# Graph layer on one core: where the edge numbers are loaded, when accumulators and one-hots run, and how the last blocks end

## The chip, the cores and the metric

The kernel runs on one core of a Trainium2 chip. The metric is the device time of one execution in microseconds, the median of several. The engines are called as the profile calls them: PE is TensorE's matrix products and PEld its weight loads, DVE is VectorE, ACT is ScalarE, POOL is GpSimd, SP is SyncE. A "q" behind an engine's name (SPq, ACTq, DVEq) is its sequencer, which issues DMAs and handles semaphores.

## What is computed

```python
def _L0_gnn_ref(input, heads, tails, rel, W_self, b_self, W_rel, b_rel):
    h_self = input @ W_self.T + b_self
    H_all = jnp.einsum('rod,nd->rno', W_rel, input) + b_rel[:, None, :]
    msg_to_heads = H_all[rel, tails]
    msg_to_tails = H_all[rel + R, heads]
    agg = segment_sum(msg_to_heads, heads, N) + segment_sum(msg_to_tails, tails, N)
    return jax.nn.relu(h_self + agg)
x = _layernorm(x + _L0_gnn_ref(x, src, dst, edge_type_8, ...), axis=-1)
```

N is 625 nodes of D = 512 features, there are R = 8 relations (16 weight matrices with the two directions), and 20625 edges. x is f32.

## The kernel before

Nodes are cut into NB = 5 blocks of 128 rows, the last of 113; D into KD = 4 chunks of 128. Every f32 operand of a product is split into a high and a low f16 part, and a product is three matmuls (high-high, high-low, low-high). ACT makes the high part, DVE (later POOL) the low part. The program has these stages.

**Start (to about 20 us).** SP issues, in this order, for each k the chunk of x transposed (L273) and of the self weight (L274), then the first relation weight of 1 MB (L275) and b_self (L276). ACT issues two loads of the edge numbers (source, target, type) ahead of anything else (L410), then converts each chunk of x (L418) and weight (L421). DVE runs one in-order queue: x_part(0) is the low part of x's and of the weight's chunk 0 (L591, L594), then it waits for both loads of edge numbers and makes from them, in small dependent steps (L602, L604), the head's block, then x_part(1), x_part(2), more steps (L607, L608), x_part(3), and the key and code of each edge (L610 to L618); then four low parts of the first relation weight (L623) and five accumulators (L634: b_self added to the self product, `acc`). PE makes the self products k by k (L858, L865), where it waits for the parts.

**Seeded groups (about 20 to 172 us).** 50 groups n of 12 matmuls (L840, in two halves of six) compute x times weight for ten of the weights. Group n uses PSUM bank n % 5. ACT puts the bias into the bank first (`seed`, L491, three groups ahead), PE adds the products, ACT evacuates the high part (L518), DVE subtracts to make the low part (L753), and only then is the bank free. In the same groups the edges are sorted into buckets. DVE compares keys with buckets (`one_hot`, L660) for 42 quads q of edge columns, and PE ranks them by a matrix (L901), two products per quad; row 0 of each one-hot is the room that earlier ones have left, written by a memset for the first (L747) and by ACT from the product before for every later one (`take_room`, L499). DVE places edges by rank, PE moves them (L909). At the top of the loop, after all five accumulators, come the first one-hot and its room row; HOT_LEAD more one-hots follow. ACT issues the bias of the next weight (L457) behind a wait for a whole weight's groups, and for the first weight for all five accumulators (`h_t`).

At n = 42 (SORTED_AT) DVE takes the sorted edges out. A unit is one of 40 small adjacency blocks, each one-hots by DVE (`one_hots`, L691 and six of L696), six products on PE (`unit_products`, L878) and two evacuations by ACT (`unit_out`, L479, L481), whose first must be done before the next unit's products. HOT_AT says after which group's subtraction DVE makes which unit's one-hots: units 0 and 1 at n = 42 and 43, units 2 to 6 at n = 45 to 49, where PE makes the products of units 0 to 4 (UNIT_AT). DVE's order within a group is: low part of the next weight (`w_turn`, L623), subtraction (L753), one-hots.

**Relations (about 172 to 444 us).** For each relation PE adds adjacency times H into the five banks (L957): 20 steps s, direction d = s // 10, two steps (six and four matmuls) per block of output rows. Units of the next relation go behind steps 1, 5, 9, 13, 17, and products for the remaining weights into bank 5 (`b_h2`) behind steps 10, 12, ... of the first six relations. Before relation 0 ACT copies the five accumulators into the banks (L525), after the last group and behind unit 4's evacuation; PE waits for each bank's copy before the block's first step (`acc_in`). SP transposes every unit's block by DMA (L295).

**End.** Block m is complete after step 10 + 2 m + 1 of the last relation (`out_mm`). DVE then adds the residual with relu (L792), normalises block m - 1 (L807, L811), takes statistics (L798, L801); ACT takes the root (L558), keeps the bank in `acc` for a further round (L553) and writes the output of blocks 0 to 3 (L565). DVE writes that of block 4 (L814). SP stores each block when it is done (L329), block 4 in two loads out, of 112 rows and one. Rounds beyond the first are run only when a bucket overflows, which it doesn't here.

Of the kernel before, what the change touches and what calls it, by code (L numbers as in the profile page):

```python
# [5 lines left out]
D = 512  # L6
# [8 lines left out]
OUT_ROWS = [(m * P, m, 0, P) for m in range(NB - 1)]  # L15
OUT_ROWS += [((NB - 1) * P, NB - 1, 0, LASTP // 16 * 16),
             ((NB - 1) * P + LASTP // 16 * 16, NB - 1, LASTP // 16 * 16, LASTP)]
# [82 lines left out]
HOT_AT = {SORTED_AT: 0, SORTED_AT + 1: 1} | {n: u + 2 for n, u in UNIT_AT.items()}  # L100
assert SORTED_AT + 1 < min(UNIT_AT)


def build(nc, x, xt, ends, w_self, b_self, w, b, out):
# [7 lines left out]
    with ctx:  # L112
# [13 lines left out]
        def slot_f32(s, parts=P):  # L126
# [59 lines left out]
        stats = sb("stats", [P, NB, 6], f32)  # L186
# [51 lines left out]
        acc_in = sem("acc_in")  # L238
        acc_ev = sem("acc_ev")
# [8 lines left out]
        FIN = [(what, m) for m in range(NB) for what, m in  # L248
               [("y", m)] + ([("rstd", m - 1), ("shift", m - 1)] if m else []) + [("stats", m), ("mv", m)]]
        FIN += [("rstd", NB - 1)]  # L250

# [19 lines left out]
        def _(sp):  # L271
# [12 lines left out]
            with sp.Fori(0, reg) as rnd:  # L284
# [42 lines left out]
                for at, m, low, high in OUT_ROWS:  # L327
                    sp.wait_ge(o_done, rnd * NB + m + 1)
                    sp.dma_start(out[at:at + high - low, :], o[low:high, m, :]).then_inc(out_done, 16)  # L329
# [72 lines left out]
        def _(act):  # L402
# [79 lines left out]

            with act.Fori(0, reg) as rnd:
# [21 lines left out]
                for n in range(SEEDED):  # L505
# [38 lines left out]
                for m in range(NB):  # L544
# [5 lines left out]
                def keep(m):  # L550

                    act.wait_ge(fin_step, fin_at(rnd, "y", m))
                    nc.scalar.activation(acc[:, m, :], bank[m][:, :], ACT.Copy).then_inc(acc_ev, 1)  # L553

                for m in range(NB):
# [5 lines left out]
                    if m:  # L561
                        keep(m - 1)
                    if m < NB - 1:
# [4 lines left out]
                keep(NB - 1)  # L568
# [7 lines left out]
        def _(dve):  # L576
# [11 lines left out]
            def x_part(k):  # L588
# [432 lines left out]
```

## Time and profile before

| | us |
|---|---|
| median of 3 runs | 451.44 (451.34 to 452.12) |
| the profiled execution | 451.37 |
| its span | 449.5 |

| engine | busy us | share of the span | instructions |
|---|---|---|---|
| PE | 437.9 | 97% | 2350 |
| DVE | 278.7 | 62% | 718 |
| ACT | 194.6 | 43% | 418 |
| POOL | 75.5 | 17% | 72 |

The granted clock of TensorE is 0.996 of full speed over the span. The difference between time and span, 1.9 us, lies before and after the first and last recorded instruction. An engine's share is a mean over all stages: DVE is at nine tenths and more of most slices up to about 170 us and at two to five tenths of them afterwards. A line of the timeline gives start, duration, engine, line, operation and tiles, and in brackets how long the engine was idle before it and whom it waited for. The end of a matmul is modelled, and consecutive instructions of an engine overlap by up to a tenth of a microsecond, so the start of the next one is the better measure.

### The profile page before, as it was taken

To read this page: it belongs to the slowest core of one execution; us is meant where nothing else is said; L and a number is where in the kernel's file an instruction comes from. 1 tells how busy PE (TensorE), PEld (TensorE's weight loads), DVE (VectorE), ACT (ScalarE), POOL (GpSimd) and SP (SyncE) were. 2 spreads that over 40 slices of the span, in tenths; PEclk is the share of its full clock that TensorE was granted. 3 is DMA by queue.
4 is the path that set the end of the run, shared out by engine and by line. 5 is a ranking of instruction groups with operands and counts; after the bars stand their busy time and mean duration, and the time that the engine had idled before them with its cause. 6 is when DMAs were issued, how large, how long until landed. Compare 5 with 4: busy or idle time off the path is not lost.

```text
span 449.5 us, 7997 instructions
## 1 busy us (share of the span) xinstructions
PE 437.9 (97%) x2350; PEld 220.6 (49%) x2350; DVE 278.7 (62%) x718; ACT 194.6 (43%) x418; POOL 75.5 (17%) x72
## 2 busy tenths in 40 slices
PE   8999999999999998999999999999999999999994
PEld 5455555555555454544544545454554454545441
DVE  4989999999999997443455425554344443443025
ACT  5576667666766455242242134224224213412205
POOL 4000000000000000144044134215405313420000
PEclk9999999999999999999999999999999999999998
DMA  8703321332033056104112311410411110193103
GB/s 284 278 23 118 119 94 25 117 118 94 26 118 120 15 137 148 31 15 132 32 22 52 113 20 38 122 29 15 131 29 28 39 29 15 38 126 48 29 1 115
DMA packets 34603, 34.63 MB, mean 77 GB/s; under 512 B 27695, under 2 KB 27820, under 8 KB 32398
## 3 DMA queue, kind: packets, MB, share of 16 engines
q1 hardware_dynamic: 31972, 29.57, 25.0%
q10 hardware_dynamic: 2602, 4.71, 3.5%
q8 instruction: 14, 0.23, 0.2%
q14 instruction: 15, 0.12, 0.1%
HBM read 26.43 MB, written 1.28 MB: 62 GB/s over the span
## 4 chain that ended last, share of the span: by engine, by line
PE 90%; DVE 4%; DMA 2%; ACT 1%; issue 1%; SPq 1%; ACTq 0%; DVEq 0%
PE bank L840 43%; PE bank L957 38%; PE bank L878 5%; PE bank L901 2%; PE bank L909 2%; DMA Hb<-in_xt_dram 2%; DVE whl L623 1%; DVE acc L634 1%; DVE oh L696 1%; DVE Hb L753 0%; SPq L274 0%; SPq L273 0%; ACT Hb L518 0%; ACT Hb L479 0%; DVE XT L591 0%
## 5 line engine op out<-in xcount | busy, mean ns | idle before, releaser
L840 PE MATMUL bank<-whl,XT 128*128 128x512 f16 x960 | 224.5, 379 | 0.5 <-DVE whl L623 0.5
L957 PE MATMUL bank<-Hb 128*128 (+1 forms) x800 | 183.4, 379 | 1.8 <-ACT bank L525 1.8
L840 PEld LDWEIGHTS bank<-whl,XT 128*128 128x128 f16 x960 | 91.6, 97 | 98.6 <-issue 1.0
L957 PEld LDWEIGHTS bank<-Hb 128*128 128x128 f16 x800 | 77.9, 98 | 87.9 <-issue 2.0
L691 DVE TENSOR_TENSOR oh<-iota,edges 128x768 f16<-128x768 f16 x40 | 38.2, 956 | 68.6 <-PE bank L878 68.4
L384 POOL TENSOR_TENSOR whl<-wf,whl 128x512 f16<-128x512 f32 x24 | 28.1, 1170 | 243.7 <-ACT whl L451 243.7
L696 DVE TENSOR_SCALAR oh<-iota,edges 128x210 f16<-128x210 f16 x240 | 67.0, 349 | 0.0
L473 ACT ACTIVATE Hb<-t 128x512 f32 x30 | 18.9, 630 | 93.7 <-DVE t L649 93.7
L649 DVE SCALAR_TENSOR_TENSOR t<-bias,bank 128x512 f32<-128x512 f32 x30 | 20.6, 687 | 61.0 <-PE bank L840 61.0
L374 POOL TENSOR_TENSOR Hb<-t,Hb 128x512 f32 x30 | 42.6, 1422 | 79.3 <-ACT Hb L473 79.3
L479 ACT ACTIVATE Hb<-bank 128x420 f16<-128x420 f32 x40 | 20.6, 515 | 78.3 <-PE bank L878 78.3
L518 ACT ACTIVATE Hb<-bank 128x512 f16<-128x512 f32 x50 | 29.8, 597 | 42.7 <-PE bank L840 42.7
L683 DVE TENSOR_SCALAR oh<-iota_mark,rank,code_i 126x128 f16<-126x128 f16 x165 | 40.4, 308 | 0.1
L753 DVE TENSOR_TENSOR Hb<-bank,Hb 128x512 f16<-128x512 f32 x50 | 34.5, 689 | 6.6 <-ACT Hb L518 6.3
L491 ACT ACTIVATE bank<-bias 128x512 f32<-128x512 f32 x50 | 29.1, 582 | 8.8 <-DVE Hb L753 5.8
L623 DVE SCALAR_TENSOR_TENSOR whl<-wf,whl 128x512 f16<-128x512 f32 x44 | 29.8, 683 | 0.2 <-DVE code_i L618 0.2
L499 ACT ACTIVATE Hb<-bank 1x240 f16<-1x240 f32 x82 | 28.3, 345 | 3.3 <-PE bank L901 3.2
L878 PE MATMUL bank<-oh 128*128 128x210 f16 x240 | 28.5, 253 | 0.4 <-ACT Hb L481 0.4
L413 ACT ACTIVATE whl<-wf 128x512 f16<-128x512 f32 x44 | 26.8, 615 | 2.2 <-DMA wf<-in_w_dram 2.2
L878 PEld LDWEIGHTS bank<-oh 128*128 128x128 f16 x240 | 22.4, 98 | 10.1 <-ACT Hb L481 0.9
L672 DVE TENSOR_REDUCE rank<-bank 126x4 f32<-126x480 f32 (+1 forms) x42 | 26.9, 641 | 0.0
L901 PE MATMUL bank<-Hb,before_m 126*128 126x240 f16 x83 | 22.2, 268 | 0.8 <-DVE Hb L747 0.8
(75 smaller groups left out, 176.6 us busy)
## 6 DMA issues: line engine op xcount, KB each, us to landing
wf<-in_w_dram SPq DMA_DIRECT2D x17, 1024.0 KB, 4.8
bias<-in_b_dram ACTq DMA_DIRECT2D x17, 256.0 KB, 3.2
Hb<-in_xt_dram SPq DMA_DIRECT2D x4, 320.0 KB, 5.7
wf<-in_w_self_dram SPq DMA_DIRECT2D x4, 256.0 KB, 6.3
Hb<-in_x_dram SPq DMA_DIRECT2D x1, 1024.0 KB
out_dram<-Hb SPq DMA_DIRECT2D x4, 256.0 KB
Hb<-Hb SPq DMA_TRANSPOSE x40, 2.6
Hb<-in_b_self_dram SPq DMA_DIRECT2D x1, 256.0 KB, 9.7
```

Source lines behind the costliest of these rows:

```text
L374: nc.gpsimd.tensor_tensor(Hb[:, ds(slot, 1), m, 1, :].rearrange("p a d -> p (a d)"), t[:, gg % 2, :], Hb[:, ds(slot, 1), m, 0, :].rearrang ...
L491: nc.scalar.activation(bank[n % NB][:, :], bias[:, n // NB % 2, :], ACT.Copy, scale=H_SCALE)\
L518: nc.scalar.activation(Hb[:, n // NB, n % NB, 0, :], bank[n % NB][:, :], ACT.Copy).then_inc(h_hi, 1)
L623: v.scalar_tensor_tensor(whl[:, slot, 1, k * D:(k + 1) * D], wf[:, slot, k * D:(k + 1) * D], W_SCALE, whl[:, slot, 0, k * D:(k + 1) * D], ...
L683: last = v.tensor_scalar(placed[:, j % (RING * QUAD), :], iota_mark[0:ROWS, :], rank[:, j:j + 1], code[:, j:j + 1], ALU.is_equal, ALU.mult)
L691: v.tensor_tensor(ohh[:, par, :, :], iota1[:, 0:P].unsqueeze(1).to_broadcast([P, T, P]), edges[:, 0, ds(u_local * T, T)].unsqueeze(2).to_b ...
L696: last = v.tensor_scalar(oht[:, par, j, :], iota1[:, 0:TW], edges[:, 1, ds(c, 1)], None, ALU.is_equal)
L753: v.tensor_tensor(Hb[:, n // NB, n % NB, 1, :], bank[n % NB][:, :], Hb[:, n // NB, n % NB, 0, :], ALU.subtract).then_inc(h_t, 1)
L840: last = nc.tensor.matmul(dest[:, :], XT[:, k, xh, m * P:(m + 1) * P], whl[:, wslot, wh, k * D:(k + 1) * D], start=(k, xh, wh) == mm[0] an ...
L878: last = nc.tensor.matmul(b_a[ts // 2][:, ts % 2 * TW:(ts % 2 + 1) * TW], ohh[:, up, j, :], oht[:, up, j, :], start=j % CAP_T == 0, stop=j ...
L901: nc.tensor.matmul(bank[rank_bank(q)][:, a * PW:(a + 1) * PW], before_m[0:ROWS, :], hot[:, q, a * PW:(a + 1) * PW], start=True, stop=True) ...
L957: last = nc.tensor.matmul(bank[nb][:, :], lhs[:, kb, nb * P:(nb + 1) * P], Hb[:, ds(slot + d, 1), kb, hl, :].rearrange("p a d -> p (a d)") ...
```

## The change

Five edits in one:

1. ACT issues the two loads of edge numbers right behind the conversion of x's chunk 0. DVE's x_part is cut in two (`x_low`, `w_self_low`), and x's chunk 1 gets its low part ahead of the wait for the edge numbers; the weight's chunk 1 follows the first four steps.
2. The first one-hot and its room row (`first_hot`) go between accumulators 2 and 3, and for a next round to the end of the loop.
3. The copy of accumulator m into its bank (`take_acc`) goes into the seeded groups, one group behind the group that last used the bank; the fifth follows the last group, ahead of unit 4's evacuation.
4. SORTED_AT stays at 42, and the one-hots of units 0 and 1 go to n = 43 and 44.
5. The blocks end in the order 4, 0, 1, 2, 3 (ENDS). The last is made in two halves of 256 columns, the upper half in `b_h2`, into which ACT copies what the bank holds after step 7; residual and statistics are taken by halves, the aggregate over both. DVE writes the output of block 3, whose store is one load out of 128 rows.

The diff, cut to its core:

```diff
+ENDS = [NB - 1] + list(range(NB - 1))
+LAST = ENDS[-1]
+HALF = D // 2
...
-HOT_AT = {SORTED_AT: 0, SORTED_AT + 1: 1} | {n: u + 2 for n, u in UNIT_AT.items()}
+HOT_AT = {SORTED_AT + 1: 0, SORTED_AT + 2: 1} | {n: u + 2 for n, u in UNIT_AT.items()}
...
             nc.scalar.activation(sd[:, 0:1], zero_f[:, :], ACT.Sqrt).then_inc(sd_first, 1)
-            for low, high in ((0, EVEN_EP), (EVEN_EP, EP)):
-                act.dma_start(ends_i[low + 1:high + 1, :, :], ends[low:high, :, :]).then_inc(ends_in, 16)
...
                     .then_inc(x_hi, 1)
+                if k == 0:
+                    for low, high in ((0, EVEN_EP), (EVEN_EP, EP)):
+                        act.dma_start(ends_i[low + 1:high + 1, :, :], ends[low:high, :, :]).then_inc(ends_in, 16)
                 act.wait_ge(ws_in[k], 16)
...
+            def take_acc(rnd, m):
+
+                act.wait_ge(h_t, rnd * GPR + SEEDED + m + 1)
+                nc.scalar.activation(bank[m][:, :], acc[:, m, :], ACT.Copy).then_inc(acc_in, 1)
...
                         take_room(2 * n + 2)
+                    if n > SEEDED - NB:
+                        take_acc(rnd, n - 1 - (SEEDED - NB))
+                take_acc(rnd, NB - 1)
                 unit_out(rnd * UPR + NB - 1, NB - 1, 0)
-                for m in range(NB):
-                    act.wait_ge(h_t, rnd * GPR + SEEDED + m + 1)
-                    nc.scalar.activation(bank[m][:, :], acc[:, m, :], ACT.Copy).then_inc(acc_in, 1)
...
-            x_part(0)
+            x_low(0)
+            w_self_low(0)
+            x_low(1)
             dve.wait_ge(ends_in, 32)
...
-            x_part(1)
-            x_part(2)
+            w_self_low(1)
+            x_low(2)
+            w_self_low(2)
...
+            def first_hot(rnd):
+
+                dve.wait_ge(key_done, rnd + 1)
+                one_hot(rnd, 0)
+                dve.wait_ge(hot_done, rnd * QUADS + 1)
+                v.memset(hot[0:1, 0, 0:PW], ROOM).then_inc(room_done, 1)
+
             dve.wait_ge(bself_in, 16)
             for m in range(NB):
+                if m == SEED_LEAD:
+                    dve.wait_ge(const_done, 5)
+                    first_hot(0)
                 dve.wait_ge(h_mm, m + 1)
...
-                for m in range(NB):
+                for i, m in enumerate(ENDS[:-1]):
                     residual(m)
-                    if m:
-                        normalise(m - 1)
+                    if i:
+                        normalise(ENDS[i - 1])
                     statistics(m)
-                normalise(NB - 1)
+
+                residual(LAST, 0, HALF)
+                normalise(ENDS[-2])
+                fin("y0", LAST)
+                v.bn_stats(stats[:, NB - 1, :], y[:, LAST, 0:HALF]).then_inc(fin_step, 1)
+                residual(LAST, HALF, D)
+                fin("y", LAST)
+                v.bn_stats(stats[:, NB, :], y[:, LAST, HALF:D]).then_inc(fin_step, 1)
+                fin("stats", LAST)
+                gate(dve)
+                v.bn_aggr(mv[:, LAST, :], stats[:, NB - 1:NB + 1, :].rearrange("p s w -> p (s w)"))\
+                    .then_inc(fin_step, 1)
+                normalise(LAST)
...
                 dve.wait_ge(round_step, rnd * 4 + 4)
+                first_hot(rnd + 1)
...
+                        if d and not build_next:
+                            nb = ENDS[nb]
                         lhs = (AT, A)[d][par]
+                        if d and not build_next and nb == LAST:
+
+                            low = s % 2 * HALF
+                            dest = b_h2[:, 0:HALF] if low else bank[nb][:, 0:HALF]
+                            pe.wait_ge(half_in, rnd + 1)
+                            for kb in range(NB):
+                                for hl in range(2):
+                                    last = nc.tensor.matmul(
+                                        dest, lhs[:, kb, nb * P:(nb + 1) * P],
+                                        Hb[:, ds(slot + d, 1), kb, hl, low:low + HALF]
+                                        .rearrange("p a d -> p (a d)"),
+                                        start=False, stop=(kb, hl) == (NB - 1, 1), skip_group_check=True)
+                            last.then_inc(out_mm, 1)
+                            continue
```

## Rows read from the trace of the kernel before

**Rows 1.** The page, part 1: engine, busy us, share of the span, instructions
```profile
PE 437.9 (97%) x2350; PEld 220.6 (49%) x2350; DVE 278.7 (62%) x718; ACT 194.6 (43%) x418; POOL 75.5 (17%) x72
```

**Rows 2.** Waits of PE, whole span: line, whom it waited for, us, times, longest
```profile
PE bank L957 <- ACT bank L525: 1.8, 1, 1.8
...
PE bank L901 <- DVE Hb L747: 0.8, 1, 0.8
PE bank L840 <- DVE whl L623: 0.5, 1, 0.5
PE bank L878 <- ACT Hb L481: 0.4, 1, 0.4
```

**Rows 3.** Timeline, 0 to 22 us: start, duration, engine, line, operation
```profile
1.11 1.12 ACTq L410 DMA_DIRECT2D ends_i<-in_ends_dram  x2
...
4.43 0.74 ACT L418 ACTIVATE XT<-Hb 128x640 f16<-128x640 f32 x1 [1.96 <-DMA Hb<-in_xt_dram]
...
7.20 0.24 DVE L602 TENSOR_SCALAR hb_f<-ends_i 126x165 f32<-126x165 int32 x1
...
8.58 0.82 DVE L591 SCALAR_TENSOR_TENSOR XT<-Hb,XT 128x640 f16<-128x640 f32 x1
...
9.92 0.82 DVE L591 SCALAR_TENSOR_TENSOR XT<-Hb,XT 128x640 f16<-128x640 f32 x1
```

**Rows 4.** Timeline, 19 to 32 us, around the first rank product
```profile
21.16 0.35 ACTq L457 DMA_DIRECT2D bias<-in_b_dram  x1
21.55 0.26 DVE L747 MEMSET Hb<- 1x240 f16 x1
21.63 0.60 ACT L491 ACTIVATE bank<-bias 128x512 f32<-128x512 f32 x1 [0.49 <-DVE acc L634]
...
21.95 0.27 PE L901 MATMUL bank<-Hb,before_m 126*128 126x240 f16 x1 [0.82 <-DVE Hb L747]
...
22.34 0.36 ACT L499 ACTIVATE Hb<-bank 1x240 f16<-1x240 f32 x1
```

**Rows 5.** Chain, 0 to 60; then DMA of 5 to 5.5; issues of 8.2 to 8.3
```profile
3.63 6.95 DMA Hb<-in_xt_dram
...
q10 hardware_dynamic: 4, 0.00, 1.9%
...
bias<-in_b_dram ACTq DMA_DIRECT2D x1, 256.0 KB, 6.4
```

**Rows 6.** Timeline, 150 to 182 us, from the sorted edges to relation 0
```profile
152.80 0.96 DVE L691 TENSOR_TENSOR oh<-iota,edges 128x768 f16<-128x768 f16 x1
...
154.79 0.68 DVE L623 SCALAR_TENSOR_TENSOR whl<-wf,whl 128x512 f16<-128x512 f32 x1
...
172.03 0.51 ACT L479 ACTIVATE Hb<-bank 128x420 f16<-128x420 f32 x1
172.31 0.67 DVE L753 TENSOR_TENSOR Hb<-bank,Hb 128x512 f16<-128x512 f32 x1
...
172.66 2.69 ACT L525 ACTIVATE bank<-acc 128x512 f32<-128x512 f32 x5
...
173.80 2.33 PE L957 MATMUL bank<-Hb 128*128 x10 [1.75 <-ACT bank L525]
```

**Rows 7.** Chain, 395 to 460 (start, us, what); then timeline, 432 to 450
```profile
399.80 0.55 PE bank L878 x6
400.35 4.32 PE bank L957 x20
...
443.66 0.69 DVE L792 SCALAR_TENSOR_TENSOR Hb<-bank,Hb 113x512 f32<-113x512 f32 x1 [0.23 <-PE bank L957]
...
444.55 0.69 DVE L798 BATCH_NORM_STATS2 stats<-Hb 113x6 f32<-113x512 f32 x1
...
446.22 0.55 DVE L814 TENSOR_SCALAR Hb<-Hb,mv,rstd 113x512 f32<-113x512 f32 x1
...
446.79 0.66 SPq L329 DMA_DIRECT2D out_dram<-Hb  x2
```

More of the change, by code:

```diff
@@ L13 @@
 LASTP = N - (NB - 1) * P
-OUT_ROWS = [(m * P, m, 0, P) for m in range(NB - 1)]
-OUT_ROWS += [((NB - 1) * P, NB - 1, 0, LASTP // 16 * 16),
-             ((NB - 1) * P + LASTP // 16 * 16, NB - 1, LASTP // 16 * 16, LASTP)]
+ENDS = [NB - 1] + list(range(NB - 1))
+LAST = ENDS[-1]
+HALF = D // 2
+OUT_ROWS = [((NB - 1) * P, NB - 1, 0, LASTP // 16 * 16),
+            ((NB - 1) * P + LASTP // 16 * 16, NB - 1, LASTP // 16 * 16, LASTP)]
+OUT_ROWS += [(m * P, m, 0, P) for m in range(NB - 1)]
 OUTS = len(OUT_ROWS)
@@ L245, in build @@
         o_done = sem("o_done")
-        FIN = [(what, m) for m in range(NB) for what, m in
-               [("y", m)] + ([("rstd", m - 1), ("shift", m - 1)] if m else []) + [("stats", m), ("mv", m)]]
-        FIN += [("rstd", NB - 1)]
+        FIN = []
+        for i, m in enumerate(ENDS[:-1]):
+            FIN += [("y", m)] + ([("rstd", ENDS[i - 1]), ("shift", ENDS[i - 1])] if i else [])
+            FIN += [("stats", m), ("mv", m)]
+        FIN += [("y0", LAST), ("rstd", ENDS[-2]), ("shift", ENDS[-2]), ("stats0", LAST),
+                ("y", LAST), ("stats", LAST), ("mv", LAST), ("rstd", LAST)]
         def fin_at(rnd, what, m):
@@ L543, in _ @@
                 act.wait_ge(xn_in, rnd * 32 + 32)
-                for m in range(NB):
+                for m in ENDS:
                     rows = P if m < NB - 1 else LASTP
@@ L552, in keep @@
                     act.wait_ge(fin_step, fin_at(rnd, "y", m))
-                    nc.scalar.activation(acc[:, m, :], bank[m][:, :], ACT.Copy).then_inc(acc_ev, 1)
-                for m in range(NB):
+                    if m != LAST:
+                        nc.scalar.activation(acc[:, m, :], bank[m][:, :], ACT.Copy).then_inc(acc_ev, 1)
+                        return
+                    nc.scalar.activation(acc[:, m, 0:HALF], bank[m][:, 0:HALF], ACT.Copy)
+                    nc.scalar.activation(acc[:, m, HALF:D], b_h2[:, 0:HALF], ACT.Copy).then_inc(acc_ev, 1)
+                act.wait_ge(half_mm, rnd + 1)
+                nc.scalar.activation(b_h2[:, 0:HALF], bank[LAST][:, HALF:D], ACT.Copy).then_inc(half_in, 1)
+                for i, m in enumerate(ENDS):
                     rows = P if m < NB - 1 else LASTP
@@ L786, in fin, with residual @@
                     dve.wait_ge(fin_step, fin_at(rnd, what, m))
-                def residual(m):
+                def residual(m, low=0, high=D):
                     rows = P if m < NB - 1 else LASTP
-                    dve.wait_ge(xs_done, rnd * NB + m + 1)
-                    dve.wait_ge(out_mm, rnd * NB + m + 1)
-                    v.scalar_tensor_tensor(y[0:rows, m, :], bank[m][0:rows, :], 0.0, xs[0:rows, m, :],
-                                           ALU.max, ALU.add).then_inc(fin_step, 1)
+                    ended = ENDS.index(m) + (m == LAST and low > 0)
+                    dve.wait_ge(xs_done, rnd * NB + ENDS.index(m) + 1)
+                    dve.wait_ge(out_mm, rnd * (NB + 1) + ended + 1)
+                    products = b_h2[:, 0:HALF] if m == LAST and low else bank[m][0:rows, low:high]
+                    v.scalar_tensor_tensor(y[0:rows, m, low:high], products, 0.0,
+                                           xs[0:rows, m, low:high], ALU.max, ALU.add).then_inc(fin_step, 1)
                 def statistics(m):
@@ L963, in relation @@
                             last.then_inc(out_mm, 1)
+                        if not build_next and s == LAST * 2 + 1:
+                            last.then_inc(half_mm, 1)
                         if what == "a" and build_next:
```

51 lines of the change are left out of this document (25 added, 26 removed).

## The prediction

> **What bounds the kernel now.** I read the page's busy shares first, then TensorE's waits, then the chain at both ends. TensorE (PE) is busy 437.9 of 449.5 us [rows 1], so an edit counts only if it removes an idle time of PE, lengthens PE's stream, or moves the tail behind the last product. The waits of PE name all there is to win inside the stream [rows 2]: 1.8 us before relation 0's products (L957), for ScalarE's copies of the accumulators (L525); 0.8 us at the first rank product (L901), for VectorE's room row (L747); 0.5 us in the seeded groups, for a weight's low part (L623); 0.4 us at a unit's products (L878), for ScalarE's L481. Then I read what each of these waits is fed by. At the start VectorE is the feeder: from 7.2 us on it goes from one instruction to the next [rows 3] until the room row at 21.55 [rows 4]. What lengthens VectorE's queue there is paid in full, though PE looks busy meanwhile.
>
> The drawn idle is a little short of the true one: 20 products follow one another in 4.32 us [rows 7], 10 in 2.16, while the 10 from 173.80 are drawn as 2.33 [rows 6]. A wait's real length is the drawn one plus about 0.15.
>
> **Edge numbers behind x's first chunk.** Before, ScalarE issues both loads of the edge numbers at 1.11, and the first x chunk is converted from 4.43 on [rows 3]. The edge numbers' last packets run after 5.0 [rows 5]; with them out of the way I take x's chunk to land at 4.0 (bounds 3.6 and 4.4) and PE to start about half a microsecond sooner. ScalarE's sequencer issues the loads (1.12 us for both) while the conversion runs, so they cost that engine nothing. PE's earlier start is worth nothing by itself, since VectorE ends the stage.
>
> VectorE's queue is reordered: low part of x0, of w0, of x1, then the wait for both loads of edge numbers, four steps of 1.38 us together (7.20 to 8.58), w1's low part (0.6), then x2's low part. Before, x2's low part starts at 9.92 [rows 3]. Now it starts at E + 1.98, E being the landing of the second load. All of VectorE behind it moves by D = E - 7.94. Queued behind this wait are all the low parts PE needs for k = 1 to 3, the key, four low parts of the first relation weight, the accumulators and the first one-hot. If E were 7.5 or less, x1's arrival would bound it and D would be -0.4.
>
> E is nowhere in this trace; it is bounded by loads issued earlier and later. The edge numbers themselves took from 1.11 to a little over 5.0, say 4.4 [rows 3, 5]: issued at 4.0 they land at 8.4. That was with nearly empty queues. At 4.0 SP has issued seven of its ten loads, and one has landed. The x chunk issued by SP at 3.63 lands 6.95 later; the bias issued by ScalarE at 8.26, on the same queue as the edge numbers, lands 6.4 later [rows 5], and it is no larger than they are. 4.0 + 6.4 is 10.4. The second load goes out half a microsecond after the first: 10.9 for the late bound. I take E = 10.1, near the bias's row, because the backlog at 4.0 is like that at 8.26 and not like that at 1.11; a little under it, because the 1 MB weight is issued only at 4.9. D = **+2.15 us** (bounds 0.4 and 3.0). VectorE is late by this, and PE pays it in one or more idles between 11 and 24 us.
>
> The Trainium skill (DMA: Bandwidth & Descriptors, "Queues, rings and completion order") says that each DMA engine takes turns between the queues that have work. By that the edge numbers get half the rate at once whatever SP has outstanding. The bias's 6.4 us for 256 KB does not look like that, but it is one row; what the rule would give is the second rival below.
>
> **First one-hot and room row ahead of the accumulators 3 and 4.** This removes PE's 0.8 at L901: the room row would be there at about 20.6 on the old clock, before PE asks. But the step (the one-hot follows accumulator 4, which is done just before L457's 21.16, and the room row ends at 21.81: 0.6 to 0.7 us [rows 4]) now stands before accumulator 4, and ScalarE's bias load (L457) waits for all five accumulators. Behind that load ScalarE has the seed of bank 3 and the second room row (L499), which PE's second rank product needs. Old clock: accumulator 4 done 0.7 later, bias issue 21.86 to 22.20, seed 22.32 (as 21.63 follows 21.16), second room row 22.84 to 23.20, rank product 23.3. Before, the seed ran at 21.63, the second room row at 22.34, and PE reached that product at about 23.36 without a wait (21.95 plus 0.11 plus six products at 0.216). So the wait moves from the first to the second rank product: gain 0.05, not 0.8. Bounds: 0 and 0.8.
>
> **Units one group later.** Now the one-hots of unit 0 (from 152.80, two microseconds) stand before the low part of the weight's last quarter (154.79), for which PE waits at group 45 [rows 2, 6]. Moved behind it, that low part runs at 152.80 and the 0.5 goes. The bias issue and seed behind that group's subtraction come 2 us sooner too, so unit 0 is evacuated before PE asks, and the 0.4 at L878 goes. With the 0.15 each: **-1.2**. Unit 1's one-hots would end at about 158.6, unit 1's products then start at about 160.7: not late.
>
> **Accumulators loaded one by one.** Four copies (0.6 each) fall into ScalarE's idle time between groups, the fifth waits for the last group's subtraction. The 1.8 (true 1.9) goes. What is late next: unit 4's evacuation now stands behind the fifth copy, which waits for L753. That ran 172.31 to 172.98; VectorE's queue there is dense, and by the reordering 0.97 of it comes sooner (the stall-free order starts L753 at 171.34). Fifth copy 172.1, evacuation to 173.35 (it took 0.75 before the copies began at 172.66 [rows 6]). PE, without the waits, starts relation 0 at 173.80 - 1.2 - 1.9 = 170.7 and wants unit 4 after ten products, at 172.86. New wait: 0.5. Net -1.4. Together with the part above **-2.6 us** (bounds -3.1 without that new wait, and -1.6 if the evacuation is a microsecond later). Unit 4's transposed block is needed only 8 steps later.
>
> **The end.** The blocks end in the order 4, 0, 1, 2, 3, the last in two halves of 256 columns. PE: 20 products of 256 for 10 of 512. Six of 210 columns take 0.55 [rows 7], 0.09 each with a weight load of 98 ns beside them; by columns 256 is 0.11, and 20 of them 2.2 against 2.16: +0.02. The copy of the upper half on ScalarE has the time from the block's seventh step on and hides.
>
> The Trainium skill (TensorE: Matmul & The Clock Gate, "What overlaps and what doesn't") says that a weight load overlaps running products only at another row group. By this, ten more loads of 98 ns would cost 1 us. Six products with their loads in 0.55 speak against it.
>
> Tail, from the last product's end T = 443.57. VectorE before: 0.69 residual from 443.66, two small steps, statistics from 444.55, output step 446.22 to 446.77, loads out from 446.79 [rows 7]; that is T + 3.2. Now block 2's statistics hold VectorE to T - 0.13, so the first half's residual is not done under the products but at T. Then: residual half 0.34, rstd and shift 0.28, statistics half 0.34, residual half 0.42, statistics half 0.46, gap 0.16, makes the aggregate at T + 1.9 against T + 1.83. (Halves are estimated at 0.42 by 0.69 for 512 less its column part.) Halving gains nothing: each half pays its fixed part, +0.05. The store gains: one load out instead of two saves one issue of about 0.3, and 128 rows instead of 112 give back a tenth. Tail: **-0.2 us** (bounds +0.3 and -0.8). The next round's one-hot, now at the end of VectorE's program, takes 0.7 under the store's 2.7.
>
> **Sum**, on the profiled execution's own 451.37 (span 449.5 and 1.9 around it; the median is 0.07 more): 451.37 + 2.15 - 0.05 - 2.6 - 0.2 = 450.7.
>
> **Rivals.**
> (1) *The edge numbers come late, much as computed*, E between 9.6 and 10.9: D 1.7 to 3.0, time 450.2 to 451.5. For: the rows of 6.4 and 6.95. My forecast, chance 0.52.
> (2) *They share the engines at once*, E about 8.4: D 0.45, and 449.0 (448.6 to 450.1). This is what the skill's rule named above would do. For: the edge numbers' own 4.4. Against: the bias. Chance 0.22.
> (3) *Slower*: the second load goes out behind SP's 1 MB weight issued at 4.9. It then lands between 10.9 and the bias's 14.7 [rows 5], say 12.3; D is 4.4 and the time 452.9. It decides once x's chunk lands no sooner than now (4.43), so that ScalarE's second issue falls behind 4.9, and the kernel is slower from E = 11.8 on. For: my 4.0 is an estimate with 0.4 of margin. Chance 0.16.
> (4) *The change doesn't do what it says in the middle*: the wait for the accumulators comes back whole as a wait for unit 4, with 1.2 of the 2.6 left; 451.5 to 452. Chance 0.10.
>
> **How the numbers follow.** 0.2% (0.9 us) is about what a measurement of this kernel can tell from no change: faster is under 450.5, slower over 452.3. Faster: rival 2 and four tenths of case 1, 0.42. Slower: rival 3 and a little of 4, 0.19. Same: 0.39. The range goes from inside rival 2 to inside rival 3: 448.9 to 452.6. The forecast's own is 450.2 to 451.5.
>
> **What would show it.** VectorE's first edge step at 10.1 with over 2 us of idle before it (under 8.5 for rival 2, over 11.8 for 3). PE starts half a microsecond sooner but idles 2 us more before 24 us. L901's wait is on ScalarE's L499 copy, not on the room row. No wait on L623; one of about 0.5 on L481 in place of 1.8 on the accumulators. Output step starts at T + 2.7. I am wrong if the edge numbers land before 8.5, or if VectorE was not what ended the start.

## The result and the profile after

| | median us | executions | ratio to before, 95% interval |
|---|---|---|---|
| before | 451.44 | 9 | |
| changed | 452.98 | 9 | 1.0026 (1.0017 to 1.0035) |

The change makes the kernel 1.5 us slower, where I had forecast 0.7 us faster, 450.7 (448.9 to 452.6). The profiled execution took 453.19 us, its span is 451.2: 1.6 more than before's (451.17 against 449.54).

The page of the changed kernel, the engines' busy time of part 1 and the shares of the chain that ended last (part 4):

```profile
PE 439.2 (97%) x2360; PEld 221.8 (49%) x2360; DVE 279.6 (62%) x722; ACT 195.2 (43%) x420; POOL 75.7 (17%) x72
...
PE 86%; DVE 8%; DMA 2%; issue 2%; ACT 1%; ACTq 0%; DVEq 0%
```

The waits of PE in the changed kernel, over the whole span:

```profile
PE bank L909 <- DVE whl L621: 3.2, 1, 3.2
PE bank L901 <- DVE zeros L603: 1.2, 1, 1.2
PE bank L952 <- ACT Hb L515: 0.8, 1, 0.8
PE bank L929 <- ACT Hb L492: 0.3, 1, 0.3
PE bank L909 <- ACT whl L432: 0.2, 1, 0.2
```

None of the four waits of [rows 2] is left. 0.8 at L952 (L901 before) is now on ScalarE's room row, L515 (L499 before); 1.8 for the accumulators and 0.4 at the second unit have become 0.3 at unit 5, which waits for unit 4's evacuation (L492); the weight's 0.5 is gone. The 1.2 at L901 is the wait ahead of the warm-up products, which the kernel before has too; L901 there was another line. New is a wait of 3.2 in the start, for the low part of the self weight's chunk 1. The start of the timeline says why (compare [rows 3]):

```profile
3.80 0.74 ACT L426 ACTIVATE XT<-Hb 128x640 f16<-128x640 f32 x1 [1.33 <-DMA Hb<-in_xt_dram]
3.81 1.09 ACTq L430 DMA_DIRECT2D ends_i<-in_ends_dram  x2
...
5.63 5.57 PE L909 MATMUL bank<-whl,XT 128*128 128x512 f16 x25 [0.25 <-ACT whl L432]
...
10.99 0.74 ACT L426 ACTIVATE XT<-Hb 128x640 f16<-128x640 f32 x1 [0.75 <-DMA Hb<-in_xt_dram]
12.22 0.25 DVE L631 TENSOR_SCALAR hb_f<-ends_i 126x165 f32<-126x165 int32 x1 [4.36 <-DMA ends_i<-in_ends_dram]
12.42 0.63 ACT L432 ACTIVATE whl<-wf 128x512 f16<-128x512 f32 x1 [0.69 <-DMA wf<-in_w_self_dram]
...
14.21 0.82 DVE L615 SCALAR_TENSOR_TENSOR XT<-Hb,XT 128x640 f16<-128x640 f32 x1
...
14.44 6.16 PE L909 MATMUL bank<-whl,XT 128*128 128x512 f16 x20 [3.23 <-DVE whl L621]
```

x's chunk lands at 3.8 and the first product starts at 5.63, a microsecond sooner than before. But the edge numbers, issued at 3.81, are there only at 12.2; VectorE stands idle for 4.4 us in front of them, and x2's low part starts at 14.21 instead of 9.92: 4.3 us late.

What VectorE is late by arrives at the second rank product (timeline of the changed kernel around it, compare [rows 4]):

```profile
25.07 0.27 PE L952 MATMUL bank<-Hb,before_m 126*128 126x240 f16 x1
...
26.07 0.35 ACTq L468 DMA_DIRECT2D bias<-in_b_dram  x1
26.54 0.60 ACT L507 ACTIVATE bank<-bias 128x512 f32<-128x512 f32 x1 [1.13 <-DVE acc L684]
...
27.08 0.34 ACT L515 ACTIVATE Hb<-bank 1x240 f16<-1x240 f32 x1
...
27.48 0.28 PE L952 MATMUL bank<-Hb,before_m 126*128 126x240 f16 x1 [0.84 <-ACT Hb L515]
```

The first rank product, at 25.07, no longer waits. The second came at 23.36 before and comes at 27.48 now: +4.1. The middle (timeline of the changed kernel, compare [rows 6]):

```profile
174.78 2.32 PE L1024 MATMUL bank<-Hb 128*128 x10
174.92 0.60 ACT L497 ACTIVATE bank<-acc 128x512 f32<-128x512 f32 x1
175.36 0.68 DVE L789 TENSOR_TENSOR Hb<-bank,Hb 128x512 f16<-128x512 f32 x1
...
176.07 0.60 ACT L497 ACTIVATE bank<-acc 128x512 f32<-128x512 f32 x1 [0.56 <-DVE Hb L789]
...
177.01 0.34 ACT L492 ACTIVATE Hb<-bank 128x210 f16<-128x210 f32 x1
...
177.40 0.72 PE L929 MATMUL bank<-oh 128*128 128x210 f16 x6 [0.31 <-ACT Hb L492]
```

Unit 5 starts at 177.40. Before, it came after ten products from 173.80, at 175.97. PE was 4.12 late at 27.48 and is 1.43 late here: the middle has given back 2.7. From unit 5 to the end of the span it is 273.8 us against 273.6. So the account closes: +4.1 in the start, -2.7 in the middle, +0.2 at the end is 1.6, the span's difference.

### The profile page after: what moved, and what is told of

It reads as the page before. It is cut to its first block, busy times and chain, and to the rows that moved or that the text cites. A ratio compares the mean times of both kernels' runs of the same rounds, so it can differ in the third digit from the quotient of the medians.

```text
span 451.2 us, 8026 instructions
## 1 busy us (share of the span) xinstructions
PE 439.2 (97%) x2360; PEld 221.8 (49%) x2360; DVE 279.6 (62%) x722; ACT 195.2 (43%) x420; POOL 75.7 (17%) x72
## 3 DMA queue, kind: packets, MB, share of 16 engines
HBM read 26.43 MB, written 1.28 MB: 61 GB/s over the span
## 4 chain that ended last, share of the span: by engine, by line
PE 86%; DVE 8%; DMA 2%; issue 2%; ACT 1%; ACTq 0%; DVEq 0%
PE bank L891 41%; PE bank L1024 37%; PE bank L929 4%; PE bank L952 2%; PE bank L960 2%; DMA ends_i<-in_ends_dram 2%; DVE oh L736 1%; DVE oh L731 1%; DVE Hb L789 1%; DVE whl L654 1%; DMA Hb<-in_xt_dram 1%; DVE acc L684 1%; DVE whl L621 0%; DVE XT L615 0%; DVE hb_f L633 0%
## 5 line engine op out<-in xcount | busy, mean ns | idle before, releaser
L1024 PE MATMUL bank<-Hb 128*128 (+1 forms) x790 | 181.2, 379 | 0.0
L1024 PEld LDWEIGHTS bank<-Hb 128*128 128x128 f16 x790 | 76.9, 98 | 84.8
L515 ACT ACTIVATE Hb<-bank 1x240 f16<-1x240 f32 x82 | 28.3, 345 | 3.2 <-PE bank L952 3.2
L952 PE MATMUL bank<-Hb,before_m 126*128 126x240 f16 x83 | 22.2, 268 | 0.8 <-ACT Hb L515 0.8
```

What stands on the lines that cost most here:

```text
L952: nc.tensor.matmul(bank[rank_bank(q)][:, a * PW:(a + 1) * PW], before_m[0:ROWS, :], hot[:, q, a * PW:(a + 1) * PW], start=True, stop=True) ...
L1024: last = nc.tensor.matmul(bank[nb][:, :], lhs[:, kb, nb * P:(nb + 1) * P], Hb[:, ds(slot + d, 1), kb, hl, :].rearrange("p a d -> p (a d)") ...
```

## Experiments

**1. The four parts apart.** The first edit alone, the change without the first edit, the order of VectorE's low parts alone, and the two edits of the middle alone.

edges_only is the kernel before with both pieces of the first diff, order_only with its second piece alone:

```diff
-            for low, high in ((0, EVEN_EP), (EVEN_EP, EP)):
-                act.dma_start(ends_i[low + 1:high + 1, :, :], ends[low:high, :, :]).then_inc(ends_in, 16)
...
+                if k == 0:
+                    for low, high in ((0, EVEN_EP), (EVEN_EP, EP)):
+                        act.dma_start(ends_i[low + 1:high + 1, :, :], ends[low:high, :, :]).then_inc(ends_in, 16)
...
-            x_part(0)
+            x_low(0)
+            w_self_low(0)
+            x_low(1)
...
-            x_part(1)
+            w_self_low(1)
```

without_edges is the changed kernel with both pieces undone. middle_only is the kernel before with the accumulators taken one by one and the units a group on:

```diff
+                    if n > SEEDED - NB:
+                        take_acc(rnd, n - 1 - (SEEDED - NB))
+                take_acc(rnd, NB - 1)
-HOT_AT = {SORTED_AT: 0, SORTED_AT + 1: 1} | ...
+HOT_AT = {SORTED_AT + 1: 0, SORTED_AT + 2: 1} | ...
```

> The kernel before with the first edit alone: ACT issues the edge numbers behind x's first chunk, and VectorE's low parts are in the new order. Theory (the late landing of the edge numbers holds all of VectorE and is paid in full): VectorE's first edge step starts at about 12.2 us as in the changed kernel, x2's low part 4.3 us later than before, second rank product at 27.6, time 451.4 + 4.3 = 455.7. Rival (PE had slack in the start, and part of the 4.1 us seen in the changed kernel comes from the first one-hot's new place): 453 to 454.5.

> The changed kernel with the first edit undone: edge numbers loaded at 1.1 us, low parts in the old order; one-hot, accumulators, units and end as changed. Theory: the start is as before to 0.2 us, the middle gives 2.6, the end costs 0.2: 448.9. Rival (the seeded groups or the relations lose something when PE runs closer to VectorE, which the late start of the changed kernel hid): 450 to 451.4.

> The kernel before with VectorE's new order of the low parts alone, the loads of the edge numbers stay ahead of everything. Theory (the order costs nothing, the landing does): first edge step within 1 us of before's 7.2, time 451.2 to 451.6. Rival (the order delays w1's and x2's low parts by four steps, 1.4 us, and PE pays): 452.5.

> The kernel before with the accumulators loaded one by one and the units' one-hots a group on, nothing else. Theory: no wait on L623, none at unit 1, and in place of 1.8 us for the accumulators one of 0.3 to 0.5 for unit 4's evacuation; 451.4 - 2.6 = 448.8. Rival (the two edits' gain overlaps with the start's lateness in the changed kernel and is smaller alone): 449.8 or more.

| | median us | before beside it | ratio, 95% interval |
|---|---|---|---|
| edges_only | 455.65 | 451.58 | 1.0087 (1.0074 to 1.0100) |
| without_edges | 448.97 | 451.58 | 0.9943 (0.9930 to 0.9955) |
| order_only | 451.82 | 451.58 | 1.0005 (0.9996 to 1.0014) |
| middle_only | 448.87 | 451.58 | 0.9942 (0.9929 to 0.9955) |

The four times came within 0.3 us of the theory. Two things missed it a little: in edges_only the first edge step stood at 11.8 for 12.2 in the profiled execution, one of its fastest, and order_only's median is 0.2 above the range given for it, with the first edge step at 8.28, 1.1 behind the old one instead of within 1. The first edit costs 4.1 us, and it is the load's new place, not VectorE's order. The middle alone gives 2.7. Without the first edit the change is worth 2.6 us. The rivals, by which parts hide one another, are out.

VectorE in order_only, first edge step: with the load in its old place and the order new, it has no drawn wait in front of it.

```profile
8.28 0.24 DVE L607 TENSOR_SCALAR hb_f<-ends_i 126x165 f32<-126x165 int32 x1
```

**2. What the edge numbers wait for.** Four kernels, each the changed one with one thing different: SP holds its third x chunk (sp_holds) or its fourth (sp_holds_later) back until ScalarE has issued the edge numbers; SP holds the 1 MB weight and b_self until they have landed (weight_held); SP issues them itself behind its first two loads (edges_on_sp).

`ends_sent` is a semaphore that ScalarE raises behind its two issues. In sp_holds (in sp_holds_later with k == 3):

```diff
             for k in range(KD):
+                if k == 2:
+                    sp.wait_ge(ends_sent, 1)
                 sp.dma_start(x_stage[:, k, :], xt[:, k, :]).then_inc(x_in[k], 16)
...
                         act.dma_start(ends_i[low + 1:high + 1, :, :], ends[low:high, :, :]).then_inc(ends_in, 16)
+                    act.sem_inc(ends_sent, 1)
```

In weight_held, then in edges_on_sp:

```diff
+            sp.wait_ge(ends_in, 32)
             sp.dma_start(wf[:, 0, :], w[0, :, :]).then_inc(w_in[0], 16)
```

```diff
                 sp.dma_start(wf[:, 1, k * D:(k + 1) * D], w_self[:, k * D:(k + 1) * D]).then_inc(ws_in[k], 16)
+                if k == 0:
+                    for low, high in ((0, EVEN_EP), (EVEN_EP, EP)):
+                        sp.dma_start(ends_i[low + 1:high + 1, :, :], ends[low:high, :, :]).then_inc(ends_in, 16)
```

> The changed kernel, but SP issues its third x chunk and what follows only when ScalarE has issued the edge numbers: what SP has outstanding at that moment is four loads instead of seven to nine, and every load is otherwise the same. Theory (the edge numbers' loads wait behind the loads that SP issued before them): first packets by 6.5 us instead of 8.2, first edge step at 8.0 to 9.2 us instead of 12.2, time 449.2 to 450.2. Rival (loads on ScalarE's queue are served slowly while the engines are busy, whatever stands before them): first edge step at 11 or later, time over 451.8.

> The changed kernel, but SP holds its 1 MB weight and b_self until the edge numbers have landed. Theory (the loads issued before the edge numbers hold them, the 1 MB behind only slows the last packets): the first packet of the edge numbers stays near 8.2 us, the first edge step comes at 10 to 11 us instead of 12.2, time 451.2 to 452.2. Rival (my slower case as I wrote it: the second load stands behind the 1 MB weight, and without it lands by 9.5): time under 450.7.

> The changed kernel, but the two loads of the edge numbers are issued by SP, right behind the first x chunk and the first weight chunk, instead of by ScalarE. Same bytes, same VectorE order. Theory (what decides is how much stands before them at the issue: here two loads): first edge step at 7 to 8 us, and with the first product as early as in the changed kernel the start is no later than before; time 448.6 to 449.3. Rival (the edge numbers' packets are slow for their own shape, so that they also hold x's second chunk): first edge step at 9 or later, time over 450.

> As the run in which SP holds its third x chunk back until ScalarE has issued the edge numbers, but it is the fourth x chunk that is held: six loads of SP stand before them instead of four. Theory (the edge numbers wait for the loads issued before them, in proportion): first packet between the 5.3 us of that run and the 8.2 of the changed kernel, first edge step at 9 to 10.3 us instead of 7.7 and 12.2, time 449.8 to 451.2. Rival (it is the number of loads issued after them that slows them, or all or nothing): 449.2 as in that run, or 452.9 as in the changed kernel.

The packets of ScalarE's queue (q10), by windows of half a microsecond. Changed kernel, 8 to 8.5 us (queue, packets, MB, share of 16 engines):

```profile
q10 hardware_dynamic: 2, 0.00, 5.2%
```

sp_holds, 5 to 5.5 and 6.5 to 7:

```profile
q10 hardware_dynamic: 18, 0.04, 19.1%
...
q10 hardware_dynamic: 14, 0.02, 10.1%
```

weight_held, 7.5 to 8:

```profile
q10 hardware_dynamic: 3, 0.01, 3.0%
```

sp_holds_later, 7 to 7.5:

```profile
q10 hardware_dynamic: 7, 0.01, 12.1%
```

So the first packets run at 8.15 in the changed kernel, 4.3 us after the issue, at 7.8 with the big weight held back, at 7.2 with the last two self loads held, and at 5.3 with the last four held. The first edge step of the last three (VectorE's timeline), in the order sp_holds, sp_holds_later, weight_held:

```profile
7.69 0.25 DVE L635 TENSOR_SCALAR hb_f<-ends_i 126x165 f32<-126x165 int32 x1
```

```profile
10.74 0.25 DVE L635 TENSOR_SCALAR hb_f<-ends_i 126x165 f32<-126x165 int32 x1 [3.13 <-DMA ends_i<-in_ends_dram]
```

```profile
11.92 0.25 DVE L632 TENSOR_SCALAR hb_f<-ends_i 126x165 f32<-126x165 int32 x1 [3.15 <-DMA ends_i<-in_ends_dram]
```

And edges_on_sp. SP issues x's second chunk at 2.69 there, behind the edge numbers, and at 1.73 in the changed kernel; the chunk's low part comes at 8.07 instead of 7.04, and the first edge step right behind it, without a wait for the edge numbers:

```profile
8.07 0.83 DVE L615 SCALAR_TENSOR_TENSOR XT<-Hb,XT 128x640 f16<-128x640 f32 x1 [1.64 <-ACT XT L429]
...
8.81 0.24 DVE L631 TENSOR_SCALAR hb_f<-ends_i 126x165 f32<-126x165 int32 x1
```

The profiled executions of the six kernels that share the middle and the end of the changed one:

| kernel | SP's loads issued ahead of them | first edge step | x2's low part | second rank product | time of this execution | median |
|---|---|---|---|---|---|---|
| without_edges | 1, and 2 at the second load, issued at 1.1 | 6.88 | 10.06 | 23.34 | 449.00 | 448.97 |
| sp_holds | 4 | 7.69 | 10.19 | 23.47 | 448.92 | 449.24 |
| edges_on_sp | 2, same queue | 8.81 | 10.80 | 24.07 | 449.58 | 449.76 |
| sp_holds_later | 6 | 10.74 | 12.73 | 26.00 | 451.44 | 452.37 |
| weight_held | 7, and 8 at the second load | 11.92 | 13.92 | 27.19 | 452.83 | 452.87 |
| changed | 7, and 8 at the second load | 12.22 | 14.21 | 27.48 | 453.19 | 452.98 |

The fifth column less the fourth is 13.27 or 13.28 in each: whatever delays x2's low part delays PE's stream by the same. The other half of the formula, x2's low part 1.98 behind the edge step, holds to 0.02 in the last four rows. In sp_holds the distance is 2.50, because x2's chunk is itself held back and VectorE waits for it; without_edges has the old order.

As for E, the delay goes with the loads that stand ahead of the edge numbers: 3.8 us from issue to landing with four, 6.6 with six, 8.4 with seven and eight. It isn't due to the 1 MB behind them. Holding that back brought 0.3 us, where my slower rival needs at least 2.7 (landing by 9.5). It missed the theory as well, which had the step at 10 to 11 and 451.2 to 452.2: the 1 MB hardly slows the last packets either. The rival of sp_holds, that ScalarE's queue is slow as such, is out.

How the delay grows between four loads and seven is not settled. sp_holds_later lies between its neighbours in its profile, but the step was at 10.7 against 9 to 10.3 expected, and that execution is one of its two fastest. Its median of 452.37 missed my 451.2 by a microsecond and is within 0.6 of the changed kernel's, nearly what the rival of all or nothing had. Most of its executions had later edge numbers than the profiled one, if the formula holds for them too; they were not profiled. edges_on_sp fell between its theory and its rival: 8.8 us for the edge step and 449.76, instead of 7 to 8 and at most 449.3. What it pays is SP's issue of the edge numbers, by which x's second chunk is issued a microsecond later. No place behind x's first chunk beat the old one.

**3. The first one-hot.** Alone, and with ScalarE's bias load moved behind the second room row.

hot_only is the kernel before with the first of these, hot_bias_later with both:

```diff
+                if m == SEED_LEAD:
+                    dve.wait_ge(const_done, 5)
+                    first_hot(0)
```

```diff
-                    w_high(rnd, G, gg, scaled=False, bias_k=0)
+                    w_high(rnd, G, gg, scaled=False, bias_k=0 if n else KD)
...
                         take_room(2 * n + 1)
+                    if n == 0:
+                        act.wait_ge(h_t, NB * (rnd * SINGLES + 1))
+                        act.dma_start(bias[:, 1, :], b[1:2, :].to_broadcast([P, D])).then_inc(b_in[1], 16)
```

> The kernel before with the first one-hot and its room row moved ahead of accumulators 3 and 4, nothing else. Theory (the wait moves to the second rank product, behind ScalarE's bias load that waits for all five accumulators): no wait on the room row, one of 0.8 us on L499, time 451.3 to 451.5. Rival (the move takes its 0.8 us): 450.6.

> As the one before, but ScalarE's first bias load in the loop, with its wait for the five accumulators, goes behind the second room row. Theory: with that queue entry out of the way neither rank product waits, 451.4 - 0.85 = 450.6. Rival (VectorE itself is late for the second rank product, or the bias comes too late for its first seed): 451.2 to 451.6.

hot_only: 451.72 beside 451.73, ratio 0.9996 (0.9987 to 1.0006). hot_bias_later: 450.78, but with four of its twelve executions at 452.3 to 452.7 and one at 454.0, so the ratio is 0.9996 (0.9979 to 1.0013). That median is 0.2 above the 450.6 expected, but the interval holds no gain as well as one of 0.9. The profile shows where the wait went. Second rank product in hot_only, then in hot_bias_later:

```profile
23.72 0.28 PE L907 MATMUL bank<-Hb,before_m 126*128 126x240 f16 x1 [0.86 <-ACT Hb L499]
```

```profile
22.58 0.27 PE L910 MATMUL bank<-Hb,before_m 126*128 126x240 f16 x1
```

The wait is there with the bias load in front, and gone without. From x2's low part to this product it is 13.44 us in the kernel before, 13.28 in hot_only and 12.45 in hot_bias_later: the move alone is worth 0.16, and 1.0 with the bias load out of the way.

**4. End and units alone.** tail_only is the kernel before with the new order of blocks and the two halves; units_only has the new HOT_AT line alone.

> The kernel before with the new end alone: block order 4, 0, 1, 2, 3 and the last block in two halves. What the changed kernel's profile says: from the last product's end to the end of the span 6.2 us instead of 6.0, time 451.6 to 451.8. Rival (my prediction: -0.2): 451.2 to 451.3.

> The kernel before with the one-hots of units 0 and 1 one group later, nothing else. Theory: the waits on L623 and at unit 1 go, 451.5 - 1.2 = 450.3, and the wait for the accumulators stays as long as it was. Rival (what PE gains there it waits longer for the accumulators, whose copies are tied to VectorE's last subtraction): 451 or more.

tail_only: 451.64 beside 451.55, ratio 0.9999 (0.9989 to 1.0009), an interval of 0.45 us to either side, in which both the +0.2 and the rival's -0.2 lie. units_only: 450.45, ratio 0.9975 (0.9963 to 0.9988), 1.1 us for 1.2 expected, from seven executions in two groups, 449.9 to 450.5 and 451.0 to 451.4. In its profile, from the upper group, the accumulators' wait is the only one left in the stream; the 1.3 stands in front of the first self product:

```profile
PE bank L957 <- ACT bank L525: 1.7, 1, 1.7
PE bank L858 <- ACT whl L421: 1.3, 1, 1.3
```

**5. A version that beats both.** The middle's two edits, the one-hot with the bias load behind, and unit 4's evacuation ahead of the fifth accumulator; then with 56 warm-up products for 40 (best_warm), and with the first edit as in sp_holds (best_held).

best is middle_only and hot_bias_later together with the first of these, best_warm is best with the second:

```diff
-                take_acc(rnd, NB - 1)
                 unit_out(rnd * UPR + NB - 1, NB - 1, 0)
+                take_acc(rnd, NB - 1)
```

```diff
-WARM_UP = 40
+WARM_UP = 56
```

> One-hot ahead of the accumulators with the bias load behind the second room row, accumulators one by one, units a group on, and unit 4's evacuation ahead of the fifth accumulator's copy; edge numbers, VectorE's order of low parts and the end as in the kernel before. Theory: 451.5 - 2.7 - 0.9 - 0.4 (the wait for unit 4) = 447.5, and no wait of PE between 20 us and the end. Rival (the fifth copy is then late for its bank, or the gains hide one another): 448.2 or more.

> The best version so far with 56 warm-up products instead of 40. Its six executions lay in two groups, 447.0 to 447.2 and 449.2 to 449.6, and in the profiled one of the second group the first self products, begun 1.3 us after the last warm-up product, ran at 0.43 us each instead of 0.22. Theory (with the gap closed they run at full rate in every execution): all between 446.9 and 447.5. Rival (the gap is not what decides): two groups again, or all later by the added products, 448 or more.

> The best version so far, 40 warm-up products, and the first edit of the change with SP's third x chunk held back until the edge numbers are issued. Theory: the first self product starts at 5.8, right behind the warm-up, so there is one group of times; the start is 0.3 us later than with the edge numbers first (as 449.24 stands to 448.97), 447.2 to 447.7. Rival (the half rate comes whatever the gap): two groups, 449 and more in some.

| | median us | all | ratio, 95% interval |
|---|---|---|---|
| best | 448.20 | 447.01, 447.23, 447.24, 449.17, 449.50, 449.64 | 0.9921 (0.9901 to 0.9941) |
| best_warm | 447.63 | 447.17, 447.54, 447.72, 448.05 | 0.9906 (0.9891 to 0.9921) |
| best_held | 447.96 | 447.74 to 448.08, one 450.87 | 0.9929 (0.9907 to 0.9951) |

In best no wait of PE is left between 20 us and the end. The lower three of its times are as expected (447.5), the upper three are not, and the median is the rival's 448.2. Its profile, from the upper group, shows where the two microseconds may lie (PE, 6.8 to 10 us; then best_warm, 5 to 8 us):

```profile
6.89 3.41 PE L872 MATMUL bank<-whl,XT 128*128 128x512 f16 x8 [1.28 <-ACT whl L421]
```

```profile
6.86 1.47 PE L872 MATMUL bank<-whl,XT 128*128 128x512 f16 x6 [0.82 <-ACT whl L421]
```

From the start of one product to the next it is 0.43 us in best and 0.22 in best_warm. In best, PE then ends the self products later than VectorE can use them, and the second rank product comes at 24.16 instead of 22.62. That the slow products make the two groups fits, for the profile of units_only, from its upper group too, has them as well (8 products in 3.38 us from 6.87 on). It is not shown, since no execution of a lower group was profiled.

That the gap behind the warm-up decides is not shown either, and two profiles speak against it: tail_only has 1.7 us of idle before its first self product and hot_only 1.4, both longer than best's 1.28, and their products run at 0.22. With the longer warm-up all four executions lie within 0.9 us, 447.2 to 448.1; three of them are above the range expected, and four are too few to rule a second group out. best_held, with a gap of 0.1, has five of six within 0.4 us, a little above the range expected, and one at 450.87, as its rival would have it. It is no better than best_warm: even where the edge numbers come early enough, their new place brings nothing. best_warm has the lowest median of the study, 4.0 us under the kernel before beside it.

## Why the prediction was wrong

**The sum.** 451.37 + 2.15 - 0.05 - 2.6 - 0.2 was forecast. The terms measured, in the same order, +4.3, -0.15, -2.7 and +0.2: 451.37 + 1.65 = 453.0, the profile's 453.19 but for 0.2 outside the span. One term was off by 2.1 us: the price of the late edge numbers, D, and in it the step in which I took their landing, E.

**E, the landing of the edge numbers.** I took 10.1 with bounds 8.4 and 10.9; it was 12.2. The formula around it held: D = E - 7.94 gives 4.28 for 12.22, and x2's low part moved by 14.21 - 9.92 = 4.29. The issue came at 3.81 for my 4.0. What failed is the price. I took the bias's 6.4 us from issue to landing as nearly the worst case [rows 5], and then a little less; the load took 8.4.

Both grounds for that price were wrong. The bias, 256 KB, is larger than the edge numbers' 242 and not "no larger". And the backlogs were not alike. At 3.81 SP had issued 2.1 MB and 0.57 of it had run, so 1.5 MB stood ahead. At 8.26, in the kernel before, SP had issued 3.7 MB and 1.64 had run, so 2.0 MB stood ahead. The larger backlog went with the shorter time, so bytes ahead don't turn the one price into the other either. Why the bias was the quicker of the two stays open.

What the rows did offer is what lands when. x's fourth chunk, issued at 3.63, landed at 10.58 [rows 5], and my 10.1 puts the edge numbers, issued behind it, in front of it. In the changed kernel they land at 12.2, between x's fourth chunk (10.97), issued just before them, and the self weight's fourth (12.4), issued between their two loads. I had the row of 6.95 and read it as a parallel case instead of as what comes first; 10.9 was no upper bound but close to a lower one. It would have been an estimate and no strict floor. In the kernel before b_self, issued at 5.34, landed at 15.0,

```profile
Hb<-in_b_self_dram SPq DMA_DIRECT2D x1, 256.0 KB, 9.7
```

and the bias, issued 2.9 us behind it, at 14.7.

**The rivals.** The equal turns of the queues (the Trainium skill, DMA: Bandwidth & Descriptors, "Queues, rings and completion order") gave 449.0. The trace doesn't bear that out: the queue's first packet ran 4.3 us after the issue, so the turns did not begin at the issue. With four loads ahead, in sp_holds, it ran 1.4 us after it. My slower rival had the right size, 12.3 and 452.9, and the wrong mechanism: it was to decide if x's chunk landed no sooner than 4.43 (it landed at 3.80) and to come from the 1 MB weight, and weight_held takes that weight away for a gain of 0.3. Its number was right by luck.

**PE's early start** gives nothing, as said. Its 3.2 us of idle is longer than my 2, and what follows is slower too (below), and neither ends the stage.

**The first one-hot.** The forecast was that the 0.8 moves to the second rank product and the gain is 0.05. 27.48 against 27.64 (23.36 + 4.28) is 0.16, the wait is drawn as 0.84 on L515, and hot_only's time shows no effect. Right, in each step of it.

**The middle.** -2.6 forecast, -2.7 in both the trace and middle_only; units -1.2 forecast, -1.1 measured; the new wait of 0.5 is drawn as 0.31, 0.46 with the 0.15 of undrawn time. Right.

**The end.** -0.2 forecast. tail_only's time can't tell -0.2 from 0.2; the changed kernel's trace has +0.2. The halves' durations were right, their spacing not (VectorE in the changed kernel):

```profile
445.00 0.18 DVE L839 BATCH_NORM_AGGREGATE mv<-stats 128x2 f32<-128x6 f32 x1 [0.54 <-DVE stats L836]
...
445.90 0.43 DVE L864 BATCH_NORM_STATS2 stats<-Hb 128x6 f32<-128x256 f32 x1
...
446.25 0.41 DVE L830 SCALAR_TENSOR_TENSOR Hb<-bank,Hb 128x256 f32<-128x256 f32 x1
446.69 0.43 DVE L867 BATCH_NORM_STATS2 stats<-Hb 128x6 f32<-128x256 f32 x1
...
447.27 0.21 DVE L870 BATCH_NORM_AGGREGATE mv<-stats 128x2 f32<-128x12 f32 x1 [0.16 <-DVE stats L867]
...
448.11 0.55 DVE L852 TENSOR_SCALAR Hb<-Hb,mv,rstd 128x512 f32<-128x512 f32 x1
```

0.42 and 0.43 for a half against 0.69 for the whole [rows 7]: two halves cost 0.15 more than one whole each time. The output step, which I had at T + 2.7, comes at about T + 3.2: the last 20 products begin at 442.67, which puts T at about 444.9. In tail_only it comes at T + 2.9, and from its end to the end of the span it is 2.5 us instead of 2.8, so the store gains what I forecast and VectorE loses it again. Besides, the aggregate of block 2 comes 0.54 after its statistics where all others come 0.16 after; the chain draws this as issue,

```profile
444.52 0.48 issue
```

and the same gap stands in the profile of without_edges and not in that of tail_only. What it is stays open; in the changed kernel it is the 0.4 by which the output step is later than in tail_only, give or take 0.1. The halves on PE cost nothing: 20 products of 256 columns are drawn as 2.35 us, ten whole ones as 2.32 or 2.33.

## What to carry to other kernels

A load that is moved behind others is priced by its neighbours at the new place, and not by what a load of its size took elsewhere. In these runs the edge numbers landed from 0.6 us before to 0.9 us after the last load that had been issued ahead of them, be it 5.9 or 12.4 us into the kernel. If its consumer shares an in-order queue with work that a busier engine needs, every microsecond of it is paid there. When a wait is to be removed, follow the queue of the next engine past the freed instruction (here a bias load that waits for all five accumulators) before the gain is booked.

## What the runs showed of the hardware

**TensorE after an idle time.** In the changed kernel PE stood idle for 3.2 us at 11.2, and behind it products ran at half rate. The table of windows of the changed kernel, 16 to 18.7 us (us, then PE, PEld, DVE, ACT, POOL busy with instructions, PEclk, DMA share, GB/s):

```profile
16.00:18.70 2.70, 2.70 (x7) 0.91 (x6) 2.60 (x7) 1.44 (x3) 0.00 (x0) 0.51 0.02 6
```

and the same window of the kernel before:

```profile
16.00:18.70 2.70, 2.70 (x14) 1.18 (x13) 2.70 (x6) 0.28 (x1) 0.00 (x0) 1.00 0.83 243
```

7 products instead of 14: the granted clock was 0.51, its lower level of 1.2 GHz, after the idle time, and 1.00 again from 18.7 on. It did not show in the time here since VectorE was later still: the 13.27 us from x2's low part to the second rank product are the same as in the kernels without it. In best, where the start has no such slack, the eight slow products go with a second rank product 1.5 us later than best_warm's. They ran at 0.43 us each while the records show a clock of 1.00, so for the first microseconds of a kernel the spacing of the products is the better witness.

**Loads in flight.** From the first issue to the last semaphore event the same 242 KB took 4.8 us in the kernel before, with one load of SP ahead at the first issue and two at the second, 3.8 with four, 6.6 with six, and 8.4 with seven and eight. Between first and last packet it was 1.8 us in sp_holds and 3.3 in the changed kernel, so part of the delay lies behind the first packet. The 1 MB weight isn't what stretches it: in weight_held, without that, it was 3.4.
